# Vision tower, two attentions: the output projection issued in two halves of the images, the second half by operands

### What does this kernel compute?

```python
h = tokens(x)                                       # (16, 37, 192)
h = h + proj0(softmax(q @ k.T * scale) @ v)         # attention of layernorm(h), 12 heads, biases
h = h + moe0(layernorm(h))                          # 4 experts, the best one per token
h = h + proj1(local_softmax(q @ k.T * scale) @ v)   # window of 6 to either side
h = h + moe1(rmsnorm(layernorm(h)))                 # 16 experts, 4 per token
```

### What does the change do?

Each attention's end is reordered. The first half's outputs are turned, rounded and given their rests within the loop over groups. Tiles 0 and 1 are projected in the place of the eight products with ones ahead of the second half's turning, and their sums are added to h, with the statistics of both tiles, before VectorE makes the second half's rests. Tiles 2 to 4 are then projected operand by operand: all that needs x_hi, then x_lo, then x_rest. Three other PSUM banks (2, 0, 7) take the sums, and the filler products write other banks. In `norm`, for these two stages, the moments and the spread of tiles 0 and 1 come ahead of the second bank's addition.

```diff
+            def first_rows_product(w, chunk_at, ready, signal):
+                pe.wait_ge(ready, 2)
+                for t in range(2):
+                    for k, (stat, c, part) in enumerate(features(t * P, P)):
+                        last = mm(projected(t), stat, w[:, part, chunk_at[c]:chunk_at[c] + EMBED], k == 0, k == 4)
+                last.then_inc(signal, 1)
+
+            def last_rows_product(w, chunk_at, hi_ready, lo_ready, signal):
+                def product(t, k):
+                    stat, c, part = features(t * P, rows_of(t))[k]
+                    return mm(projected(t), stat, w[:, part, chunk_at[c]:chunk_at[c] + EMBED], k == 0 and t % 2 == 0, k == 4)
+                pe.wait_ge(hi_ready, 3)
+                for t in range(2, TILES):
+                    product(t, 0)
+                    product(t, 1)
+                pe.wait_ge(lo_ready, 3)
+                for t in range(2, TILES):
+                    product(t, 2)
+                pe.wait_ge(lo_ready, 4)
+                for t in range(2, TILES):
+                    product(t, 3)
+                    last = product(t, 4)
                     if t % 2 or t == TILES - 1:
                         last.then_inc(signal, 1)
...
                 for g in range(groups + 2):
                     if g < groups:
                         scores(g)
+                    if g == groups - 1:
+                        turn_outputs(0)
...
-                    if g == groups:
-                        turn_outputs(0)
                     if 1 <= g <= groups:
                         turn_probs(g - 1)
-                    if g == groups + 1:
+                    if g == groups:
                         turn_outputs(1)
                     if g >= 2:
                         values(g - 2)
-                stay_busy(BUSY_BEFORE_OUTPUTS, 6)
+                if layer == 0:
+                    pe.wait_ge(att_lo_ready, 3)
+                pe.wait_ge(s["o_ready"], groups - 2)
+                first_rows_product(w, (2 * chunk, 2 * chunk + EMBED), s["ot_lo"], s["proj_done"])
                 turn_outputs(2)
                 turn_outputs(3)
-                if layer == 0:
-                    pe.wait_ge(att_lo_ready, 3)
-                rows_product(w, (2 * chunk, 2 * chunk + EMBED), s["ot_lo"], s["proj_done"])
+                stay_busy(BUSY_BEFORE_REST, 1)
+                last_rows_product(w, (2 * chunk, 2 * chunk + EMBED), s["ot_hi"], s["ot_lo"], s["proj_done"])
...
+                for g in range(len(GROUPS) + 1):
+                    if g == len(GROUPS) - 1:
+                        outputs_hi(0)
+                    if g < len(GROUPS):
+                        soften(g)
+                    if g:
+                        keep_turned(g - 1)
+                for k in range(1, 4):
+                    outputs_hi(k)
...
+                for g in range(len(GROUPS) + 2):
+                    if g < len(GROUPS):
+                        center(g)
+                    if g in (len(GROUPS) - 1, len(GROUPS)):
+                        outputs_lo(g - len(GROUPS) + 1)
...
+                    if g >= 2:
+                        divide(g - 2)
+                first_sums(2 * layer + 1, add_output(layer))
+                outputs_lo(2)
+                outputs_lo(3)
...
+                if stage % 2:
+                    tile_moments(0)
+                    tile_moments(1)
+                    part_spread(0)
+                    add_bank(1)
+                    tile_stats(stage, 2)
+                    tile_stats(stage, 3)
...
-BUSY_BEFORE_OUTPUTS = 4
+BUSY_BEFORE_REST = 1
+
+PROJ_BANKS = [2, 0, 7]
```

More of the change, by code:

```diff
@@ L289, in bank_sums, with projected, projected_bank @@
             return last_out if k == 2 else ps[:, k, 0:2 * EMBED]
+        def projected(t):
+            return ps[0:rows_of(t), PROJ_BANKS[t // 2], (t % 2) * EMBED:(t % 2 + 1) * EMBED]
+        def projected_bank(k):
+            return ps[0:rows_of(2 * k), PROJ_BANKS[k], 0:(1 if k == 2 else 2) * EMBED]
         def up_bank(unit, part, hf):
@@ L626, in turn_rows @@
             def turn_rows(stage):
-                stay_busy(BUSY[stage], 3 if stage == 2 else 7)
+                stay_busy(BUSY[stage], (7, 1, 3, 1)[stage])
                 if stage == 0:
@@ L645, in turn_rows @@
                         if stage == 3 and t in (1, 2):
-                            stay_busy(BUSY_BETWEEN)
+                            stay_busy(BUSY_BETWEEN, 1)
                     rest.then_inc(turned, 1)
@@ L1096, in keep_turned, with outputs_hi @@
                          ).then_inc(s["pt_ready"], 1)
[L1098 to L1103, removed]
+                def outputs_hi(k):
                     hf, rest = divmod(k, 2)
@@ L1254, in tt, with tile_stats, first_sums @@
                 return dve.tensor_tensor(o, a, b, op)
+            def tile_stats(stage, t):
+                dve.wait_ge(h_ready, 3 * stage + t // 2 + 1)
+                dve.bn_stats(stats[:, t, :], h[:, t, :]).then_inc(stats_ready, 1)
+            def first_sums(stage, add_bank):
+                add_bank(0)
+                tile_stats(stage, 0)
+                tile_stats(stage, 1)
             def norm(stage, add_bank):
                 mean, var = moments[:, :, 0], moments[:, :, 1]
-                def tile_stats(t):
-                    dve.wait_ge(h_ready, 3 * stage + t // 2 + 1)
-                    dve.bn_stats(stats[:, t, :], h[:, t, :]).then_inc(stats_ready, 1)
                 def tile_moments(t):
@@ L1296, in row @@
                         dve.tensor_scalar(n[:, t, :], h[:, t, :], moments[:, t, 0:1], rstd[:, t:t + 1], sub, mult).then_inc(n_ready, 1)
[L1298 to L1306, removed]
+                if stage % 2:
[5 more added lines that the diff above has]
+                    tile_stats(stage, 3)
+                else:
+                    first_sums(stage, add_bank)
+                    add_bank(1)
+                    tile_moments(0)
+                    tile_moments(1)
+                    tile_stats(stage, 2)
+                    tile_stats(stage, 3)
+                    part_spread(0)
                 scaled(0)
@@ L1313, in norm @@
                 scaled(2)
-                tile_stats(4)
+                tile_stats(stage, 4)
                 row(0)
@@ L1456, in divide, with outputs_lo @@
                     ins.then_inc(s["o_ready"], 1)
[L1458 to L1468, removed]
+                def outputs_lo(k):
                     hf, rest = divmod(k, 2)
@@ L1481, in attention @@
                                                  ).then_inc(s["ot_lo"], 1)
+                for i in range(len(VALUE_BANKS)):
+                    spread_values(i)
+                for g in range(len(GROUPS) + 2):
[3 more added lines that the diff above has]
+                        outputs_lo(g - len(GROUPS) + 1)
+                    if g < 2:
+                        spread_values(2 * g + len(VALUE_BANKS))
+                        spread_values(2 * g + len(VALUE_BANKS) + 1)
+                    if g >= 2:
[3 more added lines that the diff above has]
+                outputs_lo(3)
             def add_output(layer):
@@ L1487, in add_bank @@
                     dve.wait_ge(A[layer]["proj_done"], k + 1)
-                    tt(bank_of(h, k), bank_sums(k), bank_of(h, k), add).then_inc(h_ready, 1)
+                    tt(bank_of(h, k), projected_bank(k), bank_of(h, k), add).then_inc(h_ready, 1)
                 return add_bank
```

### Where does the old version spend its time?

The page is one execution under the profiler, slowest core; times in us unless marked ns, Lnnn a source line. Parts: engine busy times, 40 slices in busy tenths (PEclk is TensorE's granted clock), DMA queues, the critical chain, the costliest instruction groups (busy, mean ns, idle before and its releaser), DMA issues.

```text
span 304.0 us, 5899 instructions
## 1 busy us (share of the span) xinstructions
PE 294.0 (97%) x2285; PEld 273.4 (90%) x2285; DVE 237.4 (78%) x495; ACT 151.5 (50%) x305; POOL 124.0 (41%) x138
## 2 busy tenths in 40 slices
PE   7999999999999999999999999999999999999995
PEld 7979988877899999998888789888999999999994
DVE  2688966686969697898864568778989898796775
ACT  5639922435333343430871241487776555665561
POOL 5053494734500653402259421300539538370212
PEclk9999999999999999999999999999999999999998
DMA  7998536103007253004043500007796886935002
GB/s 248 415 361 318 192 123 236 49 0 106 0 2 267 97 176 111 2 0 138 7 142 113 174 3 2 1 0 232 234 317 186 285 254 200 320 77 175 0 2 60
DMA packets 12267, 42.76 MB, mean 141 GB/s; under 512 B 1392, under 2 KB 2112, under 8 KB 11600
## 3 DMA queue, kind: packets, MB, share of 16 engines
q1 hardware_dynamic: 8608, 27.37, 26.5%
q0 software_dynamic: 3536, 14.95, 14.9%
q10 hardware_dynamic: 96, 0.06, 0.1%
HBM read 41.89 MB, written 0.49 MB: 139 GB/s over the span
## 4 chain that ended last, share of the span: by engine, by line
PE 79%; DVE 11%; ACT 3%; issue 2%; POOL 2%; DMA 1%; SPq 0%; DVEq 0%; ACTq 0%; POOLq 0%
PE ps L617 76%; DVE hid_lo L1254 2%; PE ps L750 2%; DMA w_raw<-in_w_embed 1%; DVE hn L1296 1%; DVE stats L1266 1%; PE ps L781 1%; DVE hn L1254 1%; POOL rstd L473 1%; DVE hid L1254 1%; ACT gate_bc L1052 1%; DVE hn L1632 1%; DVE prod L1695 1%; POOL factor L467 1%; ACT lin L1170 0%
## 5 line engine op out<-in xcount | busy, mean ns | idle before, releaser
L496 POOL TENSOR_TENSOR f<-f_raw,f 128x386 fp32r<-128x386 f32 (+2 forms) x76 | 78.4, 1061 | 79.2 <-DMA f<-in_ffn 47.4
L617 PE MATMUL ps<-x_hi,f 128*128 128x296 f32 x288 | 64.2, 304 | 0.2 <-ACT act L1200 0.2
L617 PE MATMUL ps<-x_rest,f 128*128 128x296 f32 x288 | 62.5, 298 | 0.0
L617 PE MATMUL ps<-f,hid_hi 128*128 128x384 f32 (+1 forms) x270 | 55.5, 325 | 0.8 <-DVE hid_lo L1254 0.5
L1254 DVE TENSOR_TENSOR hid_lo<-hid,hid_hi 128x592 fp32r<-128x592 f32 (+1 forms) x49 | 43.7, 894 | 9.9 <-ACT hid_hi L1052 9.0
L617 PEld LDWEIGHTS ps<-x_rest,f 128*128 128x128 f32 x288 | 46.7, 188 | 0.0
L617 PEld LDWEIGHTS ps<-x_hi,f 128*128 128x128 f32 x288 | 45.9, 189 | 0.7 <-ACT act L1200 0.4
L1147 ACT ACTIVATE hid<-ps,cl 128x296 f32<-128x296 f32 x48 | 24.3, 508 | 39.5 <-PE ps L617 32.7
L617 PEld LDWEIGHTS ps<-f,hid_hi 128*128 128x128 f32 x270 | 42.4, 181 | 1.3 <-DVE hid_lo L1254 0.7
L617 PE MATMUL ps<-x_lo,f 128*128 128x296 f32 x144 | 43.0, 299 | 0.0
L617 PE MATMUL ps<-f,hid_lo 128*128 128x192 f32 (+1 forms) x240 | 39.0, 264 | 0.2 <-DVE hid_lo L1254 0.2
(11 more groups left out here) (172 smaller groups left out, 515.2 us busy)
## 6 DMA issues: line engine op xcount, KB each, us to landing
f_raw<-in_ffn SPq DMA_DIRECT2D x8, 769.0 KB, 4.3
f<-in_ffn POOLq DMA_DIRECT2D x8, 769.0 KB, 4.9
f_raw<-in_ffn SPq DMA_DIRECT2D x4, 1344.0 KB, 6.1
f<-in_ffn POOLq DMA_DIRECT2D x4, 1344.0 KB, 7.6
gate_bc<-values_by_rows SPq DMA_DIRECT2D x14, 296.0 KB, 5.2
f_raw<-in_ffn SPq DMA_DIRECT2D x8, 288.0 KB, 6.5
f<-in_ffn POOLq DMA_DIRECT2D x8, 288.0 KB, 4.8
gate_bc<-values_by_rows SPq DMA_DIRECT2D x14, 148.0 KB, 6.0
```

The lines of the kernel that those rows point to most:

```text
L496: last = pool.tensor_tensor(lo[:, at:to], raw[:, at:to], hi[:, at:to].bitcast(F32), ALU.subtract)
L617: return pe.matmul(o, lhs, rhs, start=start, stop=stop, skip_group_check=True)
```

### How long did it take before?

| | |
|---|---|
| time, median of 3 runs | 305.49 us (305.38 to 305.62) |
| time of the profiled execution | 305.8 us |
| its span | 304.0 us |
| its mean granted TensorE clock | 0.997 |
| TensorE busy, share of the span | 97% |
| VectorE busy | 78% |
| ScalarE busy | 50% |
| GpSimd busy | 41% |
| chain that ended last: TensorE's share | 79% |
| the same: VectorE's share | 11% |

### Did it help?

Run time stayed within half a per cent, down by 0.41%.

The changed kernel takes 304.44 us (median of 8 executions, 304.15 to 305.21) against 305.56 us for the kernel before in the same sessions (305.33 to 305.97): ratio 0.9959, 95% interval 0.9948 to 0.9971. That is 1.12 us less, inside the range given, and a little over half of the 2.0 us that the sum came to.

A forecast was written before the change was run, and what follows sets the result against it. The bound was taken to be the VectorE-TensorE-VectorE handover at both attention ends, not the fillers. About 1.05 us (layer 0) plus 0.95 (layer 1) gave 305.49 - 2.0 = 303.5 us, range 302.8 to 304.7.

The forecast's parts named there:

- the 2.0 us that the sum came to: Both attention ends: about 1.05 us saved in layer 0 and about 0.95 us in layer 1.
- the same order: Layer 1's attention end: handover ordered as in layer 0, so again 0.8 us from products, about 0.95 us in all.
- First step that missed: After the second half's last rest: four of ten products remain, 0.6 x 1.37 = 0.82 us less in layer 0.
- Second step that missed: Group loop: first half's rests may delay the last division about 0.3 us; early first addition and projection fill slots, charged nothing.
- Third step: Behind the second addition: moments (0.16) and spread (0.08) leave, root runs early; layer 0 gains 0.2 to 0.3 us more.
- The strongest way to the other side: Added VectorE work delays second half's rests over a microsecond per layer, giving 306.3 us; slower was given 0.05.

### Why the prediction had the direction right and nearly twice the size

**What the time came from.** Before, ten projection products stood between VectorE's last rest of the second half and the addition of the second bank of sums; now four do. That handover shrank from 1.45 to 0.78 us in each of the two attentions. With the products put back to go tile by tile, and TensorE kept occupied so that its clock stayed at 1.00, the two attentions lost 0.66 and 0.71 us and the kernel took 305.89 us, as slow as before (305.76 beside it). This is the main cause.

**It needs the other half of the change.** With only VectorE's order put back (first bank's addition and statistics behind the second half's rests) the kernel took 305.66 us against 305.67: TensorE was early, but VectorE added the second bank about 0.4 us later than in the changed kernel and had the first bank's moments and spread behind it again. The handover kept 0.29 of its 0.67 us, and a delay of 0.20 us in the first half's work (below) took back most of that. The gain is neither part's alone; each, undone by itself, takes back practically all of it. In layer 1 the kernel before shows why:

```profile
186.01 0.56 DVE L1254 TENSOR_TENSOR hn<-ps,hn 128x384 f32<-128x384 f32 x1 [0.23 <-PE ps L617]
...
186.60 0.62 DVE L1266 BATCH_NORM_STATS2 stats<-hn 128x6 f32<-128x192 f32 x2
...
186.81 0.39 PE L617 MATMUL ps<-a,x_rest 128*128 128x192 f32 x2
```

VectorE added the first bank, took its statistics until 187.22 us and added the second at 187.23 without a wait, while the products of tiles 2 and 3 ended at 187.20. Two paths ended together there, one through the products of tiles 2 and 3, the other through the first bank's work on VectorE, which had itself waited 0.23 us for tiles 0 and 1; in layer 0 VectorE did wait for the products, 0.21 us. The prediction read both layers as the same order. It took the products' gain in full and booked for VectorE's part only the moments and the spread, as a term that adds.

**First step that missed: the size of the products' term.** The prediction took six tenths of ten products' 1.37 us, 0.82 us. Measured were 0.67. On the trace before, tile 2's weights begin to load at 63.48 us and tile 3's at 64.03:

```profile
63.48 0.30 PEld L617 LDWEIGHTS ps<-a,x_hi 128*128 128x128 f32 x2 [0.32 <-DVE x_rest L1480]
...
64.03 0.30 PEld L617 LDWEIGHTS ps<-a,x_hi 128*128 128x128 f32 x2
```

Five products advanced by 0.55 us, so ten by 1.10; the other 0.27 us of the stretch is the start and the last product's own length, which four products pay as ten do. Six products give 6 x 0.11 = 0.66 us. The Trainium skill's page "TensorE: Matmul & The Clock Gate", section "Single matmul latency", gives a product a fixed part beside its columns; by its formula for bf16 at the higher clock 192 columns take about 0.25 us (an estimate), and the 0.27 us here is close to it.

**Second step that missed: "I charge nothing" for the first half's early way.** The prediction saw that the last division might come 0.3 us late and thought the fillers' slot would hide it. From the attention's start the fifth group's division begins 58.90 - 27.70 = 31.20 us in, against 58.44 - 27.81 = 30.63 before: 0.57 us later. On the chain of the kernel before a group's probabilities were turned in 0.39 us (L750) and the first half's second piece stood at 58.40 us (L781); the division's row is from its timeline:

```profile
54.41 0.39 PE ps L750 x4
...
58.40 0.39 PE ps L781 x8
...
58.44 0.39 DVE L1446 RECIPROCAL o_div<-ps 37x24 f32<-37x24 f32 x2 [1.14 <-PE ps L617]
```

The first half's second piece (eight transposes, 0.39 us) now precedes the fifth group's values instead of following them, and turning one group's probabilities behind the first piece takes 0.57 us on the changed kernel's chain (54.92 us) where it took 0.39. Of the 0.57 the fillers' old slot hid all but 0.20, which reached the second half's rests in both layers. With seven of the eight transposes left out the attentions were 0.24 and 0.22 us shorter and the kernel took 304.00 us, so this delay is on the path. With the second half's products by tiles and VectorE's order both put back, so that only the first half's early way was left, executions at full clock took 305.87 to 306.19 us, over the 305.67 of the kernel before.

**Third step: 0.2 to 0.3 us from moments and spread ahead of the second addition.** 0.16 us in layer 0 and 0.14 in layer 1 were measured. In layer 0 the prediction let the last rows gain because the reciprocal root could run early. It does run early, at 64.08 us, ahead of the second addition. But in the kernel before, the root ended at 66.24 + 0.73 = 66.97 us, and VectorE was busy with the next tiles until 66.95:

```profile
66.59 0.36 DVE L1266 BATCH_NORM_STATS2 stats<-hn 128x6 f32<-128x192 f32 x1
67.00 0.67 DVE L1296 TENSOR_SCALAR hn<-hn,moments,rstd 128x192 f32<-128x192 f32 x2
```

So VectorE's own work took the root's place on the chain, and only what that work lost could count. From the second addition to the end of the first two scaled tiles it was 67.67 - 64.88 = 2.79 us and is 66.93 - 64.30 = 2.63, which is the 0.16. The first bank's moments and spread, 0.24 us in layer 0, had stood between instructions that depend on each other: with them gone the second bank's pair of moments takes 0.22 us on the chain where a pair took 0.16, and its statistics 0.62 for 0.51. In layer 1 the moments and two spreads that left were 0.29 us, and the statistics take 0.62 for 0.50. That the instructions once in between covered this wait is how I read it; no run took it apart.

**What held.** That the second half's rests would not be held up by the first bank's work on VectorE: in layer 0 the statistics end at 62.24 us and the first of those rests starts at 62.44, 0.03 us after ScalarE's rounding ended. The strongest way to the other side, these rests late by over a microsecond, did not come: they were 0.20 us late. Both layers gain alike, and nearly all of it passes to the end: the two attentions are 0.63 and 0.62 us shorter, 1.25 together, and the kernel 1.12.

### What carries over to other kernels?

When a product must wait for the last of several operands, issue by operand, not by tile: what stays behind the last arrival is one operand's share. Price it as the products left times their spacing plus one full product, not as a fraction of the old stretch. Then see what else the consumer has to do in that moment; work of an earlier piece that stands there must be moved ahead too, and what is pulled into an earlier loop must be charged against the loop's own chain.

### What was not expected of the hardware?

Projecting by operands also kept TensorE's clock: its mean was 0.997 or more in every execution of the changed kernel. With the same products by tiles TensorE stood idle for 0.92 us after some 1.5 us of short transposes and fillers, and in the profiled execution the granted clock then went to 0.50: the same product of two successive tiles, 0.55 us apart in the kernel before, came 1.07 us apart (64.18 to 65.25). Its mean clock was 0.989; the seven executions at that mean took 306.85 to 308.01 us, the two at 1.000 took 305.68 and 305.81. Four more filler products in that wait, shortening the idle time to 0.26 us, held the clock at 1.00 in this stretch of the profiled execution and brought the median from 307.12 to 305.89 us. An idle time of 0.70 us in the other attention left the clock alone in that profiled execution (1.00) and not in one with VectorE's order put back as well (0.58 in the stretch behind), so the length of the wait by itself does not decide it; what does was not tried.
